# Gated MLPs of a two-layer transformer kernel: from token-stationary products to weight-stationary products over 512 token columns

**Trace summary.** How to read it: one execution, slowest core, us unless ns; L and a number is a source line. 1 busy time by engine, 2 the same in 40 slices (tenths; PEclk the granted TensorE clock), 3 DMA queues, 4 the chain that set the end, 5 groups by cost and what they waited for, 6 DMA issues and landing times. The chain is left out here.

```text
span 762.1 us, 12685 instructions
## 1 busy us (share of the span) xinstructions
PE 614.6 (81%) x3810; PEld 537.3 (71%) x3810; DVE 480.5 (63%) x1369; ACT 276.3 (36%) x714; POOL 267.4 (35%) x411
## 2 busy tenths in 40 slices
PE   5845788723999807779888798995999999999997
PEld 0435677612788605567767587785999999999997
DVE  1522567731444335788788788774688888776765
ACT  2146333101555402344343343342344334444452
POOL 0012113675843356685585564332010100010110
PEclk9656897555999957799998899997899999999999
DMA  8198100262455331111111100101101000000000
GB/s 285 32 201 199 64 0 15 77 210 81 140 183 168 112 111 55 50 49 35 56 48 28 56 28 15 42 1 42 33 15 29 15 15 16 15 14 14 28 14 28
DMA packets 50818, 49.90 MB, mean 65 GB/s; under 512 B 24704, under 2 KB 45568, under 8 KB 50528
## 3 DMA queue, kind: packets, MB, share of 16 engines
q1 hardware_dynamic: 42832, 33.19, 15.4%
q0 software_dynamic: 5328, 14.56, 5.7%
q10 hardware_dynamic: 2624, 1.76, 0.9%
HBM read 32.97 MB, written 16.52 MB: 65 GB/s over the span
## 5 line engine op out<-in xcount | busy, mean ns | idle before, releaser
L1354 ACT ACTIVATE mlp_th<-bank 128x352 f32<-128x352 f32 x64 | 29.8, 465 | 97.5 <-PE bank L108 97.5
L1277 DVE SCALAR_TENSOR_TENSOR mlp_silu<-mlp_th,bank 128x352 f32<-128x352 f32 x64 | 33.2, 519 | 27.6 <-ACT mlp_th L1354 27.6
L108 PE MATMUL bank<-w_qkvg_hi,ret_f_hi 128*128 128x512 f32 x96 | 42.6, 444 | 2.8 <-DVE ret_f_lo L1637 2.8
L108 PE MATMUL bank<-w_mlp_hi,mlp_f_hi 128*128 128x352 f32 x128 | 44.3, 346 | 0.1
L108 PE MATMUL bank<-w_ffn_hi,mlp_f_hi 128*128 128x352 f32 x128 | 43.4, 339 | 1.0 <-DVE mlp_f_lo L1273 0.2
L1119 PE MATMUL bank<-w_exp,experts_f 128*128 x188 | 42.8, 352 | 0.6 <-issue 0.4
L108 PE MATMUL bank<-w_mlp_hi,mlp_f_lo 128*128 128x352 f32 x128 | 42.1, 329 | 0.0
L108 PE MATMUL bank<-w_mlp_lo,mlp_f_hi 128*128 128x352 f32 x128 | 42.1, 329 | 0.0
L1816 PE MATMUL bank<-ident,ret_hn 128*128 128x128 f32 x32 | 9.0, 377 | 40.4 <-DVE ret_hn L1632 24.2
L108 PE MATMUL bank<-w_ffn_hi,mlp_f_lo 128*128 128x352 f32 x128 | 41.2, 322 | 0.0
L108 PE MATMUL bank<-w_ffn_lo,mlp_f_hi 128*128 128x352 f32 x128 | 41.2, 322 | 0.0
(11 more groups left out here) (292 smaller groups left out, 2035.3 us busy)
## 6 DMA issues: line engine op xcount, KB each, us to landing
experts_xin<-slot_in SPq DMA_DIRECT2D x47, 128.0 KB, 2.1
slot_out<-experts_yout POOLq DMA_DIRECT2D x47, 128.0 KB, 2.2
ret_rope<-in_rope SPq DMA_DIRECT2D x8, 512.0 KB, 3.6
setup_wmod<-in_wmod SPq DMA_DIRECT2D x2, 1536.0 KB, 9.7
slot_in<-front_zeros SPq DMA_DIRECT2D x23, 128.0 KB, 2.1
x<-in_x SPq DMA_DIRECT2D x8, 256.0 KB, 13.4
out<-x SPq DMA_DIRECT2D x16, 128.0 KB, 1.7
w_exp<-in_w_gate SPq DMA_DIRECT2D x8, 192.0 KB, 4.2
```

Source lines behind the costliest of these rows:

```text
L108: done = nc.tensor.matmul(out, lhs[x], rhs[y], start=(first and i == 0 and k == 0), stop=(last and i == n - 1 and k == 2), skip_group_chec ...
L1277: step(nc.vector.scalar_tensor_tensor(m["silu"][s][:], m["th"][s][:], 1.0, gate_of(s, gr), ALU.add, ALU.mult))
L1354: nc.scalar.activation(m["th"][s][:], gate_of(s, gr), ACT.Tanh, scale=0.5).then_inc(th.sem, 1)
```

**Starting point.**

- median of 3 runs: 761.1 us (758.56 to 764.05)
- profiled execution's own time: 764.05 us
- its span in the trace: 762.1 us, mean granted TensorE clock 0.872
- busy over the span: TensorE (PE) 614.6 us (81%), VectorE (DVE) 480.5 (63%), ScalarE (ACT) 276.3 (36%), GpSimd (POOL) 267.4 (35%)
- retention, 326 to 528 us: PE 172.03 of 202 us, DVE 159.06, ACT 74.98, POOL 109.25
- MLP, 547 to 642 us: PE 95.00 of 95 us, DVE 78.83, ACT 39.08
- feed-forward, 656 to 754 us: PE 97.23 of 98 us, DVE 68.51, ACT 44.00

**Reference program.**

```python
# _L1_attn_ref, end (residual r2 = o @ o_w + hidden)
h = rmsnorm(residual, mlp_norm_w)
y = h @ gate_w                      # 256 -> 2 x 704
gate, y = jnp.split(y, 2, axis=-1)
h = gate * jax.nn.sigmoid(gate) * y @ down_w
return residual + h

# _L1_ffn_ref
W = (wq.astype(jnp.float32) - ZERO_POINT) * scale[:, None]    # _qlinear, scale per output
gate = jax.nn.silu(_qlinear(x, wq_gate, s_gate))
up = _qlinear(x, wq_up, s_up)
return _qlinear(gate * up, wq_down, s_down)

# around them
x = x + ga * _L1_attn_ref(h, ...)
h = _layernorm(x, axis=-1) * (1 + cb) + sb
x = x + gb * _L1_ffn_ref(h, ...)
```

**Change tried.** Both MLPs go by items of 512 tokens (two tiles of each batch row), four items each. A block of 128 weight columns stands still and the 512 tokens move, so that gate and up come out with the hidden rows on the partitions and are the stationary operand of the down product as they are, without transposes. The 704 hidden rows make six blocks (`HC`); the sixth holds the last 64 gate and 64 up columns in one. The silu is one ScalarE operation, with the gate's scale as its operand; the up scale is taken in the product, the down scale in the gate row. The MLP's weights aren't scaled any more: the norm's scale goes onto the features. `Cut` takes the weights in eight pieces again, six of gate and up, two of down, each in 4, 8 or 12 DMAs that bring the columns into the new order, with one raw buffer that is loaded again when the piece before has been split. The loops are unrolled.

```diff
@@ build
-        signals = {}
-        keep.pair("w_mlp", [KC, IG * 2 * IW])
-        keep.pair("w_mlp_down", [IG * 3, D])
+        keep.pair("w_mlp", [KC, 2 * INTER])
+        keep.pair("w_mlp_down", [HC, D])
         keep.add("r2", [B, J, D])
         with ExitStack() as tmp:
             retention(nc, sem, a, bank, keep, Memory(nc, tmp, "ret_", where), slot_out)
-        keep.pair("w_ffn", [KC, IG * 2 * IW])
-        keep.pair("w_ffn_down", [IG * 3, D])
+        keep.pair("w_ffn", [KC, 2 * INTER])
+        keep.pair("w_ffn_down", [HC, D])
         with ExitStack() as tmp:
-            gated_mlp(nc, sem, a, bank, keep, Memory(nc, tmp, "mlp_", where), ("mlp", "ffn"), out, signals)
+            gated_mlp(nc, sem, a, bank, keep, Memory(nc, tmp, "mlp_", where), ("mlp", "ffn"), out)
...
@@ Cut
+    PIECES = HC + 2
+
+    def __init__(self, nc, sem, m, a, name, which, w_in, w_down, codes):
+        self.nc, self.codes, self.w_in, self.w_down = nc, codes, w_in, w_down
+        self.src, self.src_down = a["w_" + which], a[f"w_{which}_down"]
+        self.raw = m.add(f"{name}_raw", [HC * P], I32 if codes else F32)
+        self.full = m.add(f"{name}_full", [HC * P]) if codes else self.raw
+        self.loaded, self.scaled = sem(f"{name}_loaded"), Signal(sem(f"{name}_scaled"), 1)
+        self.hi, self.lo = Signal(sem(f"{name}_hi"), 1), Signal(sem(f"{name}_lo"), 1)
+        self.arrived = []
...
+    def moves(self, t):
+        raw = self.view(self.raw, t)
+        if t < HC:
+            cut = 2 * INTER // J
+            for which in range(2):
+                for g in range(IG):
+                    at = (which * IG + g) * self.width(t)
+                    edges = sorted({t * RC, t * RC + self.width(t), *(e for e in range(0, IW, cut) if t * RC < e < t * RC + self.width(t))})
+                    for lo, hi in zip(edges, edges[1:]):
+                        n = (2 * g + which) * (IW // cut) + lo // cut
+                        yield raw[:, :, at + lo - t * RC:at + hi - t * RC], self.src[n][:, :, lo % cut:lo % cut + hi - lo]
+            return
+        parts = self.src_down[(t - HC) * (J // 2):(t - HC + 1) * (J // 2)].rearrange("a p k n -> p k a n")
+        raw = raw.rearrange("p k (a n) -> p k a n", a=J // 2)
+        last = IW - (HC - 1) * RC
+        for g in range(IG):
+            for j in range(HC - 1):
+                yield raw[g * RC:(g + 1) * RC, j], parts[j % 2 * RC:(j % 2 + 1) * RC, g * 3 + j // 2]
+            at = RC + g * last
+            yield raw[at:at + last, HC - 1], parts[RC:RC + last, g * 3 + 2]
...
+    def clear(self, v):
+        self.nc.vector.memset(self.raw[:, (HC - 1) * P:HC * P], 0).then_inc(self.lo.sem, 1)
 
     def load(self, sp, t):
-        for i, (name, _, _, _) in enumerate(self.parts):
-            sp.wait_ge(self.scaled.sem, self.scaled.before(t, i))
-            sp.dma_start(self.raw[i][:], self.a[name][bass.ds(t, 1)].rearrange("a p k n -> p (a k) n")).then_inc(self.loaded[i], 16)
+        sp.wait_ge(self.lo.sem, t + 1)
+        for dst, src in self.moves(t):
+            sp.dma_start(dst, src).then_inc(self.loaded, 16)
+
+    def arrived_at(self, t):
+        return 16 * sum(len(list(self.moves(n))) for n in range(t + 1))
...
     def scale(self, v, t):
-        for i, (_, _, _, scaling) in enumerate(self.parts):
-            v.wait_ge(self.loaded[i], t * 16 + 16)
-            v.wait_ge(self.lo.sem, self.lo.before(t, i))
-            scaling(self.full[i], self.raw[i], t).then_inc(self.scaled.sem, 1)
+        v.wait_ge(self.loaded, self.arrived_at(t))
+        self.nc.vector.tensor_scalar(self.view(self.full, t), self.view(self.raw, t), ZERO_POINT, None,
+                                     ALU.subtract).then_inc(self.scaled.sem, 1)
 
     def take_hi(self, act, t):
-        for i, (_, _, w, _) in enumerate(self.parts):
-            act.wait_ge(self.scaled.sem, self.scaled.now(t, i))
-            self.nc.scalar.copy(self.piece(w[0], t), self.full[i][:]).then_inc(self.hi.sem, 1)
+        if self.codes:
+            act.wait_ge(self.scaled.sem, self.scaled.now(t))
+        else:
+            act.wait_ge(self.loaded, self.arrived_at(t))
+        self.nc.scalar.copy(self.target(t)[0], self.view(self.full, t)).then_inc(self.hi.sem, 1)
 
     def take_lo(self, v, t):
-        for i, (_, _, w, _) in enumerate(self.parts):
-            v.wait_ge(self.hi.sem, self.hi.now(t, i))
-            self.nc.vector.tensor_tensor(self.piece(w[1], t), self.full[i][:], f32(self.piece(w[0], t)),
-                                         ALU.subtract).then_inc(self.lo.sem, 1)
-
-
-def by_column(nc, columns):
-
-    def scaling(out, raw, t):
-        for k in range(out.shape[1]):
-            last = nc.vector.tensor_scalar(out[:, k, :], raw[:, k, :], columns(k), None, ALU.mult)
-        return last
-    return scaling
-
-
-def by_constant(nc, value):
-    return lambda out, raw, t: nc.vector.tensor_scalar(out[:], raw[:], value, None, ALU.mult)
-
-
-def from_codes(nc, scales):
-
-    def scaling(out, raw, t):
-        k, n = out.shape[1], out.shape[2]
-        return nc.vector.scalar_tensor_tensor(out[:], raw[:], ZERO_POINT, scales[:, bass.ds(t * n, n)].unsqueeze(1)
-                                              .to_broadcast([P, k, n]), ALU.subtract, ALU.mult)
-    return scaling
+        hi, lo = self.target(t)
+        v.wait_ge(self.hi.sem, self.hi.now(t))
+        self.nc.vector.tensor_tensor(lo, self.view(self.full, t), f32(hi), ALU.subtract).then_inc(self.lo.sem, 1)
...
@@ gated_mlp (new)
+    Q = J // 2
+    N = 2 * B * P
+    ITEMS = Q * len(kinds)
+    G = ITEMS * HC
...
+    def GU(g): return bank[2 * (g % 2)], bank[2 * (g % 2) + 1]
+    def Y(s): return bank[4 + s]
+    def XT(c): return bank[6 + c]
...
+            cut.clear(v)
+            norm(0)
+            features_low(0)
+            for g in range(G):
+                i, j = divmod(g, HC)
+                if g == Q * HC:
+                    v.wait_ge(ready, READY)
+                product(g)
+                if j == 0 and i == 1:
+                    v.wait_ge(ready, READY)
+                    step(nc.vector.tensor_tensor(m["ffn_gate"][:], gate_row[:, :, 1, :],
+                                                 m["s_down"][:].unsqueeze(1).to_broadcast([P, B, D]), ALU.mult))
+                if j == 1 and i + 1 < ITEMS and kind(i + 1) != "mlp":
+                    moments_of_x(i + 1)
+                if j in (2, 4) and i < Q:
+                    cut.scale(v, 2 * i + j // 2 - 1)
+                hidden_low(g)
+                if j == 0 and i:
+                    add_to_x(i - 1)
+                if i + 1 < ITEMS:
+                    if j == 2:
+                        norm(i + 1)
+                    if j == 4:
+                        features_low(i + 1)
+                if j in (3, 5) and i < Q:
+                    cut.take_lo(v, 2 * i + j // 2 - 1)
+            add_to_x(ITEMS - 1)
...
+            def features_low(i):
+                v.wait_ge(f_hi.sem, f_hi.now(i))
+                hi, lo = m["f"][i % 2]
+                if kind(i) == "mlp":
+                    for c in range(KC):
+                        last = nc.vector.scalar_tensor_tensor(lo[:, c, :], XT(c)[:], keep["norm16"][:, 1, c:c + 1], f32(hi[:, c, :]),
+                                                              ALU.mult, ALU.subtract)
                 else:
...
+                    last = nc.vector.tensor_tensor(flat(lo[:]), flat(m["feat"][:]), f32(flat(hi[:])), ALU.subtract)
+                last.then_inc(f_lo.sem, 1)
...
+            def product(g):
+                i, j = divmod(g, HC)
+                part = hidden(j)
+                v.wait_ge(silu.sem, silu.now(g))
+                if g >= 2:
+                    v.wait_ge(h_hi.sem, h_hi.now(g - 2))
+                up = GU(g)[1 if whole(j) else 0][part, :]
+                hid, sil = m["hid"][g % 2][part, :], m["sil"][g % 2][part, :]
+                if kind(i) == "mlp":
+                    nc.vector.tensor_tensor(hid, sil, up, ALU.mult).then_inc(prod.sem, 1)
+                else:
+                    nc.vector.scalar_tensor_tensor(hid, up, m["s_in"][part, 1, j:j + 1], sil, ALU.mult, ALU.mult).then_inc(prod.sem, 1)
+
+            def hidden_low(g):
+                j = g % HC
+                part = hidden(j)
+                v.wait_ge(h_hi.sem, h_hi.now(g))
+                nc.vector.tensor_tensor(m["h"][1][part, j, :], m["hid"][g % 2][part, :], f32(m["h"][0][part, j, :]),
+                                        ALU.subtract).then_inc(h_lo.sem, 1)
...
+                act.wait_ge(f_lo.sem, f_lo.now(i - 1))
+                for s in range(B):
+                    for c in range(KC):
+                        cols = slice(s * 2 * P, (s + 1) * 2 * P)
+                        scale, shift = mod_col[:, 4 * KC + c, s:s + 1], mod_col[:, 3 * KC + c, s:s + 1]
+                        nc.scalar.activation(m["feat"][:, c, cols], XT(c)[:, cols], ACT.Identity, bias=shift, scale=scale)
```

(265 more changed lines are left out.)

153 lines of the change are left out of this document (29 added, 124 removed).

**After the run.** Slower: a run takes 2.9% more time than it did.

The changed kernel takes 783.43 us (median of 4 runs, 782.92 to 784.81) where the kernel before takes 761.46: a ratio of 1.0292, 95% interval 1.0253 to 1.0332. It is slower, and the forecast was 757 us with 745 to 772. The profiled execution has a span of 780.6 us.

What follows compares the result with a forecast made beforehand. The prediction took the two gated MLPs to be bound by TensorE, busy 95.00 of 95 us. About +4 us in the MLP stage against 7 to 9 us won in the retention gave net about 4 us less: 757 us, 745 to 772.

Steps and rivals of the forecast that it cites:

- sum for the MLP stage: Both gated MLPs, from about 530 us to the end: saving against loss, about 4 us longer.
- TensorE's own work, eight items: MLP stage: 24 transposes (2.6 us) and 0.5 us of gate and up time go per 512 tokens; 24 to 32 us saved.
- waits in the MLP items: MLP items: each loses 1.6 us, and about 2 more where the next weight piece comes late.
- waits in the feed-forward items: Feed-forward items: next gate product waits about 2.6 us for scaled features and a subtraction, 0.9 more for the moments.
- the last weight piece: Before the feed-forward: the last piece, in twelve small transfers, costs 4 us and holds the feed-forward 3.
- first item: Start of the MLP stage: four times as long before its first product, it starts 5 us later.
- end: End of the kernel: the last store comes about 2 us later.
- its way to the other side: MLP stage: new waits make TensorE's clock fall and late pieces cost more, 773 us; slower by over 1% had 0.22.
- The retention wins 7 to 9 us: Retention: scaling of MLP weights (0.90 and 0.25 us a turn) leaves VectorE's queue; seven to eight turns give 7 to 9 us.
- most of the transposes' time would come back as waits: MLP stage: most of TensorE's saving of 3 to 4 us per 512 tokens was expected to be lost in new waits.

**Why the prediction was wrong.**

The main cause of the slowdown is waiting that the new form brings, and the half speed behind it, not the form itself: the changed kernel took 783.43 us where the kernel before took 761.46, and 757 was forecast. With the feed-forward's weight pieces fetched earlier and the next item's features prepared one block earlier, and nothing else, the changed kernel took 0.9885 of the time of the kernel before (0.9848 to 0.9922) instead of 1.0292: these two sorts of waits cost about 31 us. The forecast knew both. The step that failed is its sum for the MLP stage, from the stage's first instruction to the end: put at 4 us longer, it was 24.2 us longer (256.6 us after 232.4). Its terms, in us, beside what the traces give (a price per item is taken three or four times, since the forecast does not say which):

| term | reckoned | measured |
|---|---|---|
| TensorE's own work, eight items | 24 to 32 saved | 18.0 saved |
| waits in the MLP items | 3.6 an item, 11 to 14 | 6.7 |
| waits in the feed-forward items | 3.5 an item, 10.5 to 14 | 9.0 more than before |
| half speed behind those waits | nothing | about 3.2 |
| the last weight piece | 7 | 11.4 |
| half speed behind that piece's two waits | nothing | about 3.4 |
| first item | 5 | 5.7 |
| end | 2 | 2.2 |

The measured terms add up to 23.5. The two rows of half speed are estimates: what the first twelve matmuls after a wait took beyond the same twelve at the full clock, as 4.53 against 2.95 us; TensorE's own work is read from the run with both moves, where the waits are gone. The sum was also added up too low from its own terms: they give 3 to 18 us of loss, and not about 4.

1. **TensorE's own work falls by 3 to 4 us per 512 tokens.** Right in kind, too much by a third at least. Its two parts, 2.6 us for the transposes and 0.5 for the columns, make 3.1. With the waits gone a feed-forward item of 512 tokens took 25.78 us after 28.2, so 2.4 us are won, and an MLP item 25.35 after 27.43, so 2.1.

2. **The feed-forward waits 2.6 us for its scaled features in each item, and 0.9 for the moments.** The wait was right: 2.49 us in each of three items; behind the moments it waited once, 1.35 us. The price was not, because it left out what the clock does next. After two of these three waits (and after the two at the step to the feed-forward) TensorE ran at a granted clock of 0.50, the lower of its two levels, for some 7 to 12 matmuls, 0.42 us apart instead of 0.23 where they have 512 columns. The prediction had the clock only as its way to the other side, with late pieces, at 773 us. An item came to 29.92 us, where 27.7 to 28.7 follows from its terms. With the features moved, the feed-forward's waits for them fell from 7.5 to 0.3 us and the kernel to 1.0103 of the one before.

3. **The last weight piece costs 4 us and holds the feed-forward 3.** This is the term of the sum that was mis-sized most: with the half speed it came to about twice that. Measured: waits of 6.0 us and then 5.3 us, with the half-speed stretches behind them. The twelve transfers take longer to issue than the 4 us allowed for the whole piece: 7.80 us, 0.65 us each. And it counted the second wait as a hold of 3 us, where the whole chain follows the late piece on ScalarE and VectorE: the high part, eight features, their low part, the sixth block's product and its two halves, and only then the last low part. With the pieces fetched as soon as the raw buffer had been read, the wait of VectorE fell from 6.28 to 0.21 us and the kernel to 1.0136 of the one before, although 6.5 us of the second wait stayed.

4. **The retention wins 7 to 9 us.** The mechanism was right, and even worth more: 12.9 us by the seventh turn. But nothing was charged against it. The same single buffer and the same twelve transfers serve the retention; ScalarE waited 15.5 us in all for the two down pieces, 8.77 us of it in the last turn, where its squares stand behind the split. So the last two turns gave 7.2 us back and the stage ended 5.7 us earlier. In three other traces with the same retention it ended 6.4 to 8.9 us earlier than the one trace of the kernel before, so the figure of 7 to 9 is not refuted. With a second raw buffer there the last turn was 4 us shorter, the stage ended 3 to 6 us earlier still, and the whole kernel took 1.0149 (1.0086 to 1.0211) of the one before. The Trainium skill, "Trainium Kernel Development and Optimization", Best Practices, asks for double buffers so that transfers overlap with work; this run agrees with it, at one more buffer.

5. **The first item starts 5 us later.** Right: between the stage's first instruction and its first gate product lie 9.15 us (524.02 to 533.17) instead of 3.5 (529.70 to 533.17). With that the whole gain of the retention is spent when the first product starts, at 533.17 us in both traces, and all of the 18.5 us between the two spans comes after it.

What was sound is the view that most of the transposes' time would come back as waits, and even their size: without the last piece TensorE waited less than reckoned. What failed is what stands beside them, the saving put too high, the last piece put too low and the half speed left out of the sum. TensorE's waits from 525 us on are 36.8 us after 4.3, of which 28.0 and 1.0 come after the first gate product.

What these runs leave open: how much of the loss is the half speed alone, beyond the estimate of some 6.6 us, since no run kept the waits and took the clock's fall away; what remains with all three mends together (earlier pieces, earlier features, a second buffer in the retention), which was not tried; and what a finer wait would give in front of the feed-forward, whose first gate product waits for the down pieces too: its features were ready at 652.57 us and it started at 655.71, so up to 3.1 us by that trace.

**What to carry to other kernels.**

When an operand is turned round to save transposes on a bound engine, look at what fed that engine in the meantime: larger items put longer chains on the other engines between two of its products, and each hole may cost a half-speed stretch beside itself. A raw buffer that is freed by the last step of a chain, where an earlier step was its last reader (as for the feed-forward's pieces here), makes the next load late by the whole chain; follow every user of a shared helper, not only the stage that the change is about. Count transfers as well as bytes: twelve small ones took 7.8 us to send. And add up the terms of a forecast again: here they gave 3 to 18 us where 4 was written.

**What the runs showed of the hardware.**

- The same wait did not always have the same price. After waits of 2.49 us TensorE fell to a granted clock of 0.50, at 687.75 us at once and at 718.7 us after four matmuls at full speed, but stayed at 1.00 from 747.58 us on, with the same closing products of a feed-forward item before each.
- Issuing one transfer took 0.33 us in the weight loads of the kernel before, and 0.63 to 0.69 us in those of the changed kernel (four in 2.51 us, twelve in 8.19). The form of the transfer is not the whole reason: the load of the rotation table in the retention, 512 KB in both kernels, took 0.33 us before and 0.60 us (median of seven) where it follows a weight piece in the queue, and the two weight loads of a turn before start 0.58 us apart. For the last down piece the issue was the larger part: of the 9.06 us from the first send to the start of VectorE's work on it, 7.80 are issue; one transfer lands 2.3 us after its issue (median).
- The new silu needs another table on ScalarE: one load of 1.28 us, at 531.69 us, between the first item's features and TensorE's first gate product. The Trainium skill, "ScalarE: Activation LUTs", What ACT_TABLE_LOAD costs, gives about 1283 ns for it; the trace agrees. No idle time of TensorE hangs on it here.
